# A decoder on one core: attended values unit by unit, the output product a slot earlier, the division behind the peak

## The chip, the core and the metric

The kernel runs on one core of a Trainium2 chip. The core has TensorE for matrix products, which writes its results to PSUM, and VectorE, ScalarE and GpSimd for the rest. Each engine works through its own list of instructions in order and waits on semaphores for the others; DMA queues move data beside them. The metric is the device time of one execution in microseconds (us), less is better.

## The reference

Thirty-two sequences of 128 tokens with 128 features pass through two decoder layers. Every step is `x = layernorm(x + step(x))`:

```
x = _layernorm(x + _L0_attn_ref(x, ...))                 # own attention, 16 heads of 64, causal
x = _layernorm(x + _L0_xattn_ref(x, ctx, mask, ...))     # cross attention, 16 heads of 8, masked
x = _layernorm(x + _L0_ffn_ref(x, ...))                  # 8 experts, top 2
x = _layernorm(x + _L1_attn_ref(x))                      # attention across the batch, by position
x = _layernorm(x + _L1_xattn_ref(x, ctx, ctx, ...))      # cross attention, 16 heads of 8, no mask
x = _layernorm(x + _L1_ffn_ref(x, ...))                  # 16 experts, top 1, limited places
```

The change concerns the two cross attentions. Each of them computes, for one sequence,

```
q, k, v = heads(x @ Wq + bq), heads(ctx @ Wk + bk), heads(ctx @ Wv + bv)
attn = softmax(where(mask, -1e18, q @ k.T / sqrt(8)))
out  = merge(attn @ v) @ Wo + bo
```

## The kernel before

`cross_attention_pass` runs twice, first with the mask (the masked pass) and later without it (the second pass). A sequence is a row of 128 tokens. The 16 heads of a row are taken in four units of four heads, so that a pass has 128 units, `u = 4 * row + g`; four rows are a quad. All four engines walk the same numbered slots `t`, each through a list of its own that is written out by hand in a `for t in range(FIRST, END)` loop: whatever stands in slot `t` of an engine's loop is put on its queue in that order. A slot stands for one unit.

The steps of a unit `u`, with the slot in which each is issued, are these. TensorE makes `scores(u)` in slot `u - 3` (line 516, in the masked pass a product with the mask before it, line 514). VectorE takes the maximum of each token and head over them, `peak(u)`, in the same slot (line 879). GpSimd spreads the negative maximum into the tile `less` in slot `u - 2` (line 771 with the mask, 774 without). TensorE makes the scores once more, turned, with `less` added to them, in slot `u` (`scores_turned`, lines 528 and 529, eight matmuls). ScalarE takes their exponential, `exp(u)` (line 644). TensorE multiplies with the values, `attend(u)` (line 543): four heads, each a product of 128 rows with 32 columns of weights in f32, which lands in its own 32 partitions of the bank `attended`. The profile counts eight matmul instructions for one `attend`, and writes a tile of the array beside each (128*32 here, 128*128 for the full array).

When the four units of a row are attended, the row goes through a second chain. ScalarE copies the bank (`attended`, line 649, slot 4r+4), TensorE turns it back (`turn_back`, line 553, end of slot 4r+5), VectorE divides by the sums of the exponentials (`divide`, lines 886 and 889, slot 4r+6), TensorE turns the result (`turn_att`, line 558, end of slot 4r+6), ScalarE and VectorE split it into a high and a low half (`att_high` line 654, `att_low` line 894, slot 4r+7), TensorE multiplies by the output weights (`out`, line 565 and the three lines of `more`), and VectorE adds the residual row and takes its statistics (`add`, lines 903, 905 and 908, slot 4r+8). The bank `misc` carries `turn_back`, `turn_att` and `out` of one row, and `turn_back` of a row waits until `add` of the row before has read it. The bank `attended` is filled by the units of a row only when the copy of the row before is done.

Beside this, eleven projection items a quad (`ctxT`, `k0` to `k3`, `xT`, `q0` to `q3`, `v`, lines 419 to 421 and 476) and the items of the expert routing (`rows`, `logits`, `ranks`) have slots of their own. GpSimd does `roots(n)` once per quad (the reciprocal root of the variances of four rows, lines 785 to 793), ahead of `less` of its slot, and sends rows to the experts by DMA (line 814). ScalarE's `norm` follows the roots, and in the second pass the `rows` item waits for it.

In TensorE's loop of the kernel before, the units are attended in pairs, at the end of every second slot. `out` stands in slot 4r+8 behind `scores(t + 3)`. In VectorE's loop `divide` stands first in its slot, ahead of `peak`.

Of the kernel before, what the change touches and what calls it, by code (L numbers as in the profile page):

```python
# [22 lines left out]
UNITS = 4  # L23
# [77 lines left out]
def cross_attention_pass(nc, tag, src, ctx_src, mask_src, dst, w, k, scale, mix):  # L101
# [3 lines left out]
    NU = B * UNITS  # L105
# [23 lines left out]
    with ExitStack() as ctx:  # L129
# [134 lines left out]
        def split_of(name):  # L264

            return names.index(name) + 1

        def row_at(t, late):
            row, rest = divmod(t - late, UNITS)
            return row if rest == 0 and 0 <= row < B else None  # L270
# [36 lines left out]
        def wait(eng, s, value):  # L307

            if value > 0:
                eng.wait_ge(s, value)  # L310
# [104 lines left out]
        def _(pe):  # L415
# [7 lines left out]
            def more(out, lh, ll, rh, rl):  # L423

                nc.tensor.matmul(out, lh, rl, start=False, stop=False, skip_group_check=True)
                nc.tensor.matmul(out, ll, rh, start=False, stop=False, skip_group_check=True)
                return nc.tensor.matmul(out, lh, rh, start=False, stop=True, skip_group_check=True)
# [74 lines left out]
            def scores(u):  # L502
                n, b, g = u // 16, u // 4 % 4, u % 4
                if u == 0:
                    pe.wait_ge(s_late, 16 * 4)
                if b == 0:
                    pe.wait_ge(s_low, highs_before(n, 6 + g) + 1)
                    pe.wait_ge(s_kb[n % 2][g], 64 * (n // 2 + 1))
                    if masked and g == 0:
                        pe.wait_ge(s_mask, n + 1)  # L510
                wait(pe, s_max, u - 1)
                out = scp[u % 2]
                if masked:
                    nc.tensor.matmul(out[:], identb[:], addmask[n % 2][:, b, :].unsqueeze(1).to_broadcast([P, HU, P]),
                                     start=True, stop=False, skip_group_check=True)
                nc.tensor.matmul(out[:], q[n % 2][:, g, b * S:(b + 1) * S],  # L516
                                 kblock[n % 2][:, g, b, :, :].rearrange("p j t -> p (j t)"),
                                 start=not masked, stop=True, skip_group_check=True).then_inc(s_S, 1)
# [14 lines left out]
            def attend(u):  # L533
                row, n, b, g = u // 4, u // 16, u // 4 % 4, u % 4
                if u == 0:
                    pe.wait_ge(s_ones, 2)
                if b == 0 and g == 0:
                    pe.wait_ge(s_v, n + 1)
                pe.wait_ge(s_exp, u + 1)
                if g == 0:  # L540
                    wait(pe, s_ev, row)
                for j in range(HU):
                    mm = nc.tensor.matmul(avp[W * j:W * j + W, g * P:(g + 1) * P], v[n % 2][:, b, 4 * g + j, :],
                                          pt[u % 3][:, j * P:(j + 1) * P], start=True, stop=True, skip_group_check=True)
                mm.then_inc(s_AV, 1)
# [14 lines left out]
            def out(row):  # L560
                if row == 0:
                    pe.wait_ge(s_wl, split_of("o"))
                    pe.wait_ge(s_obl, 1)
                pe.wait_ge(s_al, row + 1)
                nc.tensor.matmul(msc[:, P:2 * P], onesf[:], obp[:], start=True, stop=False, skip_group_check=True)
                more(msc[:, P:2 * P], attTh[row % 2][:], attTl[row % 2][:], wh["o"][:], wl["o"][:]).then_inc(s_O, 1)
# [14 lines left out]
                mm.then_inc(s_c, 1)  # L581

            for t in range(FIRST, END):
                if 0 <= t + LA < NU:
                    scores(t + LA)
                row = row_at(t, 8)
                if row is not None:
                    out(row)
                if t in slot_items:
                    item(*slot_items[t])  # L590
                if t == -6:

                    pe.wait_ge(s_vb, 1)
                    pe.wait_ge(s_stage["o"], 16)
                    nc.tensor.matmul(msc[:, 0:D], vbias_b[:], stage["o"][:], start=True, stop=True).then_inc(s_obp, 1)
                if 0 <= t < NU:
                    scores_turned(t)
                if 0 <= t - 1 < NU and (t - 1) % 2:
                    attend(t - 2)
                    attend(t - 1)  # L600
                for late, step in ((5, turn_back), (6, turn_att)):
                    row = row_at(t, late)
                    if row is not None:
                        step(row)
                if normed and t == 16 * (NQUAD - 1) + 20:
                    constant_products()
# [230 lines left out]
        def _(dve):  # L837
# [38 lines left out]
            def peak(u):  # L876
                dve.wait_ge(s_S, u + 1)
                wait(dve, s_less, u - NB + 1)
                nc.vector.tensor_reduce(negmax[u % NB][:], scp[u % 2][:].rearrange("p (h t) -> p h t", h=HU), AX.X, ALU.max,  # L879
                                        negate=True).then_inc(s_max, 1)  # L880

            def divide(row):
                i = row % 2
                dve.wait_ge(s_T4, row + 1)
                got = msc[:].rearrange("p (h d) -> p h d", d=W)
                nc.vector.reciprocal(recip[i][:], got[:, :, DH]).then_inc(s_rec, 1)
                dve.wait_ge(s_rec, row + 1)
                wait(dve, s_aT, row - 1)
                nc.vector.tensor_tensor(att[i][:], got[:, :, 0:DH], recip[i][:].unsqueeze(2).to_broadcast([P, H, DH]),
                                        ALU.mult).then_inc(s_att, 1)  # L890
# [168 lines left out]
            ins.then_inc(s_lb, 1)  # L1059
            split("k")  # L1060
            for t in range(FIRST, END):
                row = row_at(t, 6)
                if row is not None:
                    divide(row)
                if 0 <= t + LA < NU:
                    peak(t + LA)
                for late, step in ((7, att_low), (8, add)):
                    row = row_at(t, late)
                    if row is not None:
                        step(row)  # L1070
                if t in slot_items:
                    item(*slot_items[t])
                if t == FIRST:
                    for a in ("q", "v"):
                        split(a)
                if t == -12:
                    split("o")
                    dve.wait_ge(s_late, 16 * 4)
                    nc.vector.tensor_copy(vbias_b[:], vbias[:].to_broadcast([P, P])).then_inc(s_vb, 1)
                if t == -4:  # L1080
                    dve.wait_ge(s_obp, 1)
                    nc.vector.tensor_tensor(obias_v[:], obias[:], msc[:, 0:D], ALU.add).then_inc(s_ob, 1)
                if t == -2:
                    dve.wait_ge(s_obh, 1)
                    nc.vector.tensor_tensor(obp[32:33, :], obias_v[32:33, :], obh[32:33, :], ALU.subtract).then_inc(s_obl, 1)
                if t - 1 in pieces_at:
                    expert_low(pieces_at[t - 1])
                if t == 10:
                    b1_low()
                if t == 11 and planned:  # L1090
                    dve.wait_ge(s_rlate, NRL)
                    nc.vector.memset(one_e[:], 1.0)
                    nc.vector.tensor_scalar(ebase_b[:], ebase[:].to_broadcast([P, GMAX, E]), 1.0 / P, None, ALU.mult)\
                        .then_inc(s_base, 1)
                if t == 11 and not normed:
                    constant_low()
                if normed:
                    n = quad_at(t, 23)
                    if n is not None:
                        affine(n)  # L1100
                for late, step in ((RANK, place_of), (LOGIT + top + 3, gates)):
                    g = group_at(t, late)
                    if g is not None:
                        step(g)
                for i in range(top):
                    g = group_at(t, LOGIT + 1 + i)
                    if g is not None:
                        choose(g, i)
                for late, step in ((LOGIT + top + 1, less_peak), (LOGIT + top + 1, count_rows)):
                    g = group_at(t, late)  # L1110
                    if g is not None:
                        step(g)
# [1252 lines left out]
```

## Time and profile before

| what | value |
|---|---|
| median of three runs | 1493.72 us (1489.15 to 1496.82) |
| the profiled execution's own time | 1493.72 us |
| its span, first to last instruction | 1491.9 us |
| mean granted TensorE clock | 0.93 of full speed |
| busy, share of the span: TensorE matmul, VectorE, ScalarE, GpSimd | 80%, 75%, 66%, 60% |

The shares are means over stages with different limits: the own attention of the first layer fills the first 500 us or so, the masked cross pass lies around 550 to 835 us, the second cross pass around 1117 to 1364 us, and experts and the attention by position stand between and behind. What a change in the cross passes is worth is read from their own stretches. The weight loads of TensorE have a row of their own (PEld) beside its matmuls (PE).

### The profile page before, as it was taken

The numbers are of one execution on the slowest core, as the hardware profiler recorded it, in microseconds if no ns is written. First come the engines' busy times: TensorE is split into PE (matmuls) and PEld (weight loads), VectorE is DVE, ScalarE is ACT, GpSimd is POOL, SyncE is SP. The second block draws the span as 40 slices with busy tenths as digits, with TensorE's granted clock in tenths as the row PEclk, the third lists the DMA queues.
The fourth block names the chain that finished last, engine by engine and source line by source line (L and its number), as shares of the span: only waits on it lengthen the run. The fifth ranks groups of instructions, "written<-read, shape, count | busy, mean of one in ns | idle before, by whom it ended". The sixth has DMA issues, their size and how long they took to land. (4 is left out here: it accounts for less than half of the span.)

```text
span 1491.9 us, 38503 instructions
## 1 busy us (share of the span) xinstructions
PE 1194.6 (80%) x12855; PEld 868.3 (58%) x12923; DVE 1125.2 (75%) x2565; ACT 978.7 (66%) x2720; POOL 898.0 (60%) x995
## 2 busy tenths in 40 slices
PE   4999999999999869989887649982539989886690
PEld 2566666666666636656554539982416666564580
DVE  6999988989898357887887657762958788885574
ACT  3787887878788546767664349972637767664343
POOL 3766767777677355557778737773553434464364
PEclk9899999999999979999998769995969999998795
DMA  4344343433221042222210113345132222110424
GB/s 170 143 158 155 144 159 140 156 147 134 76 77 55 12 111 66 56 63 69 67 51 30 46 46 89 85 113 119 44 94 68 62 55 61 51 35 12 136 85 116
DMA packets 157044, 132.69 MB, mean 89 GB/s; under 512 B 61414, under 2 KB 114965, under 8 KB 156851
## 3 DMA queue, kind: packets, MB, share of 16 engines
q1 hardware_dynamic: 148852, 116.19, 25.2%
q0 software_dynamic: 6656, 11.94, 2.5%
q10 hardware_dynamic: 1344, 2.10, 0.6%
q8 instruction: 108, 1.77, 0.5%
q14 instruction: 84, 0.69, 0.2%
HBM read 45.52 MB, written 44.45 MB: 60 GB/s over the span
## 5 line engine op out<-in xcount | busy, mean ns | idle before, releaser
L1480 POOL TENSOR_TENSOR own_pn<-own_p,own_recip 128x512 f32<-128x512 f32 x128 | 133.4, 1042 | 129.1 <-DVE own_recip L1534 126.6
L879 DVE TENSOR_REDUCE cross_negmax<-cross_scores 128x4 f32<-128x512 f32 x256 | 174.6, 683 | 26.5 <-PE cross_scores L516 24.3
L1488 POOL TENSOR_TENSOR own_qk_sum<-own_straight,own_swapped 128x512 f32<-128x512 f32 x128 | 170.8, 1335 | 34.3 <-DMA own_swapped<-own_crossed 30.9
L1428 ACT ACTIVATE own_p<-own_scores,own_negmax 128x128 f32<-128x128 f32 x512 | 182.4, 376 | 7.0 <-DVE own_negmax L1540 6.9
L644 ACT ACTIVATE cross_pt<-cross_scoresT 128x512 f32<-128x512 f32 x256 | 152.0, 595 | 49.5 <-PE cross_scoresT L529 48.9
L771 POOL TENSOR_TENSOR cross_less<-cross_addmask,cross_negmax 128x512 bf16<-128x512 bf16 x128 | 134.5, 1066 | 65.7 <-DVE cross_negmax L879 41.0
L528 PE MATMUL cross_scoresT<-cross_identb,cross_less 128*128 128x128 bf16 x1024 | 144.0, 221 | 18.6 <-POOL cross_less L771 15.4
L774 POOL CAST cross_less<-cross_negmax 128x512 bf16<-128x512 f32 x128 | 78.7, 626 | 115.3 <-DVE cross_negmax L879 113.5
L529 PE MATMUL cross_scoresT<-cross_q,cross_kblock 128*128 128x128 f16 x1024 | 143.6, 221 | 0.0
L638 ACT ACTIVATE cross_high<-cross_proj,cross_low_bias,cross_low_rows 128x512 f16<-128x512 f32 x120 | 93.0, 776 | 66.4 <-PE cross_proj L421 64.6
L528 PEld LDWEIGHTS cross_scoresT<-cross_identb,cross_less 128*128 128x128 bf16 x1024 | 101.4, 100 | 44.4 <-POOL cross_less L771 24.0
L1421 ACT COPY own_pt<-own_turned 128x512 f32<-128x512 f32 x128 | 75.4, 589 | 75.2 <-PE own_turned L1333 72.1
L814 POOL DMA_INDIRECT slots<-mix_rows,cross_send x96 | 101.2, 1054 | 31.7 <-issue 18.6
L1896 POOL DMA_INDIRECT results<-mix0x_yo,mix0x_xg x80 | 94.1, 1176 | 41.2 <-issue 24.3
L529 PEld LDWEIGHTS cross_scoresT<-cross_q,cross_kblock 128*128 128x128 f16 x1024 | 101.2, 99 | 17.2 <-issue 1.1
L1428 ACT ACTIVATION_READ_ACCUMULATOR own_p<-own_scores,own_negmax 128x1 f32 x512 | 109.9, 215 | 0.0
L1324 PE MATMUL own_scores<-own_kh,own_ql 64*128 64x128 f16 x512 | 94.8, 221 | 18.2 <-issue 15.8
L516 PE MATMUL cross_scores<-cross_kblock,cross_q 128*128 128x512 f16 x256 | 98.5, 385 | 1.1 <-issue 0.7
L1325 PE MATMUL own_scores<-own_kl,own_qh 64*128 64x128 f16 x512 | 93.5, 218 | 0.0
L1326 PE MATMUL own_scores<-own_kh,own_qh 64*128 64x128 f16 x512 | 93.5, 218 | 0.0
L1540 DVE TENSOR_REDUCE own_negmax<-own_scores 128x4 f32<-128x512 f32 x128 | 86.9, 679 | 6.0 <-PE own_scores L1326 0.7
L1365 PE MATMUL own_attended<-own_pt,own_v 128*64 128x128 f32 x1024 | 84.2, 285 | 6.7 <-ACT own_attT L1452 4.6
(370 smaller groups left out, 4107.0 us busy)
## 6 DMA issues: line engine op xcount, KB each, us to landing
own_swapped<-own_crossed SPq DMA_DIRECT2D x256, 128.0 KB, 2.0
slots<-own_unused SPq DMA_DIRECT2D x76, 260.0 KB, 2.3
cross_kblock<-cross_krows SPq DMA_DIRECT2D x256, 32.0 KB, 1.9
cross_wstage<-in_mix_w SPq DMA_DIRECT2D x32, 256.0 KB, 3.1
mix0x_xg<-slots SPq DMA_DIRECT2D x40, 130.0 KB
cross_cin<-in_ctx SPq DMA_DIRECT2D x16, 256.0 KB
cross_xin<-after SPq DMA_DIRECT2D x16, 256.0 KB
mix1x_stage<-in_mix_w SPq DMA_DIRECT2D x16, 256.0 KB, 3.5
```

Source lines behind the costliest of these rows:

```text
L516: nc.tensor.matmul(out[:], q[n % 2][:, g, b * S:(b + 1) * S], kblock[n % 2][:, g, b, :, :].rearrange("p j t -> p (j t)"), start=not masked ...
L528: nc.tensor.matmul(o, less[u % NB][:, j, :], identb[:], start=True, stop=False, skip_group_check=True)
L529: mm = nc.tensor.matmul(o, kblock[n % 2][:, g, b, j, :], q[n % 2][:, g, b * S:(b + 1) * S], start=False, stop=True, skip_group_check=True)
L644: nc.scalar.activation(pt[u % 3][:], stp[u % 2][:], ACT.Exp, scale=scale).then_inc(s_exp, 1)
L771: ins = nc.gpsimd.tensor_tensor(less[u % NB][:], addmask[n % 2][:, b, :].unsqueeze(1).to_broadcast([P, HU, P]), shift, ALU.add)
L814: pool.indirect_dma_start(mix.slots, bass.IndirectOffsetOnAxis(ap=send[:, b, t:t + 1], axis=0), rows[:, t, b % RING, :], None, bounds_chec ...
L879: nc.vector.tensor_reduce(negmax[u % NB][:], scp[u % 2][:].rearrange("p (h t) -> p h t", h=HU), AX.X, ALU.max, negate=True).then_inc(s_max, 1)
L1324: nc.tensor.matmul(o, ql, kh, start=False, stop=False, skip_group_check=True)
L1428: ins = nc.scalar.activation(p[i][:, j, :], scp[i][:, j * P:(j + 1) * P], ACT.Exp, scale=1.0, bias=negmax[i][:, j:j + 1], accum_out=total[ ...
L1480: nc.gpsimd.tensor_tensor(pn[i][:], p[i][:], recip[i][:].unsqueeze(2).to_broadcast([P, HU, P]), ALU.mult)\
L1488: nc.gpsimd.tensor_tensor(qk_sum[f % NQS][:], straight[i][:], swapped[i][:], ALU.add).then_inc(s_qk, 1)
L1896: pool.indirect_dma_start(results, bass.IndirectOffsetOnAxis(ap=xg[j % NX][:, a, D:D + 1].bitcast(U32), axis=0), yo[j % NY][:, a, :], None ...
```

## The change

Three places in the two loops of `cross_attention_pass` change; no instruction is added or taken away, only the order in TensorE's and VectorE's lists. In TensorE's list every unit is attended by itself: the units with `u % 4` of 1, 2 and 3 at the end of slot `u + 1`, the first unit of a row at the head of slot `u + 2`, ahead of `scores`. `out` of a row moves from slot 4r+8, behind `scores`, to the end of slot 4r+7. In VectorE's list `divide` moves behind `peak` of the same slot.

```diff
             for t in range(FIRST, END):
+                if row_at(t, 2) is not None:
+                    attend(t - 2)
                 if 0 <= t + LA < NU:
                     scores(t + LA)
-                row = row_at(t, 8)
-                if row is not None:
-                    out(row)
                 if t in slot_items:
                     item(*slot_items[t])
...
                 if 0 <= t < NU:
                     scores_turned(t)
-                if 0 <= t - 1 < NU and (t - 1) % 2:
-                    attend(t - 2)
+                if 0 <= t - 1 < NU and (t - 1) % UNITS:
                     attend(t - 1)
-                for late, step in ((5, turn_back), (6, turn_att)):
+                for late, step in ((5, turn_back), (6, turn_att), (7, out)):
                     row = row_at(t, late)
                     if row is not None:
                         step(row)
...
             for t in range(FIRST, END):
-                row = row_at(t, 6)
-                if row is not None:
-                    divide(row)
                 if 0 <= t + LA < NU:
                     peak(t + LA)
-                for late, step in ((7, att_low), (8, add)):
+                for late, step in ((6, divide), (7, att_low), (8, add)):
                     row = row_at(t, late)
                     if row is not None:
                         step(row)
```

`LA` is 3, `UNITS` is 4 and `NU` is 128; `row_at(t, late)` is the row whose slot 4r + late is `t`, or None.

## Rows read from the trace of the kernel before

**Rows 1.** Stretches (masked, second pass): length, busy PE, PEld, DVE, ACT, POOL; clock, DMA.

```profile
550.80:833.40 282.60, 247.62 (x2970) 167.04 (x2968) 227.65 (x537) 186.62 (x364) 199.46 (x214) 0.98 0.21 58
1117.90:1363.70 245.80, 218.48 (x2823) 153.63 (x2822) 199.56 (x490) 170.41 (x323) 114.52 (x184) 0.99 0.19 52
```

**Rows 2.** TensorE's waits, masked pass (550 to 835): total us, times, longest.

```profile
PE cross_scoresT L528 <- POOL cross_less L771: 15.4, 15, 2.4
...
PE cross_misc L553 <- DVE cross_ysum L903: 3.6, 4, 2.1
```

**Rows 3.** TensorE's waits, second pass (1117 to 1364).

```profile
PE cross_misc L553 <- DVE cross_ysum L903: 4.8, 6, 1.4
PE cross_proj L479 <- ACT mix_rows L664: 4.0, 7, 0.6
...
PE cross_misc L565 <- DVE cross_attTl L894: 3.3, 9, 1.0
```

**Rows 4.** TensorE's timeline around one pair: start us, duration, instruction.

```profile
1180.82 0.22 PE L528 MATMUL cross_scoresT<-cross_identb,cross_less 128*128 128x128 bf16 x1
1180.87 0.22 PE L529 MATMUL cross_scoresT<-cross_q,cross_kblock 128*128 128x128 f16 x1
1181.02 0.65 PE L543 MATMUL cross_attended<-cross_pt,cross_v 128*32 128x128 f32 x16
1181.60 0.33 PE L558 MATMUL cross_misc<-cross_ident,cross_att 128*128 128x128 f32 x1
```

**Rows 5.** Timeline cut inside that pair, matmuls, then weight load; [idle before].

```profile
1181.27 0.40 PE L543 MATMUL cross_attended<-cross_pt,cross_v 128*32 128x128 f32 x8
...
1181.38 0.29 PE L543 MATMUL cross_attended<-cross_pt,cross_v 128*32 128x128 f32 x4
...
1181.60 0.14 PEld L558 LDWEIGHTS cross_misc<-cross_ident,cross_att 128*128 128x128 f32 x1 [0.20 <-issue]
```

**Rows 6.** TensorE's timeline in the first layer, into 128x64 tiles.

```profile
210.20 0.38 PE L1297 MATMUL own_misc<-own_wvh,own_xl 128*128 128x512 f16 x1
210.42 0.38 PE L1298 MATMUL own_misc<-own_wvh,own_xh 128*128 128x512 f16 x1
210.73 0.66 PE L1365 MATMUL own_attended<-own_pt,own_v 128*64 128x128 f32 x8
```

**Rows 7.** Instructions of the attend line, and its engine's idle time before them.

```profile
L543 PE MATMUL cross_attended<-cross_pt,cross_v x2048: 272/273/423, 553.7 to 1364.3; 128*32 128x128 f32 x187
...
  ACT cross_pt L644: 0.2, 1
```

**Rows 8.** Timeline around the roots, masked pass; one earlier wait first.

```profile
662.78 0.23 PE L528 MATMUL cross_scoresT<-cross_identb,cross_less 128*128 128x128 bf16 x1 [1.06 <-POOL cross_less L771]
...
693.69 0.18 DVE L908 BATCH_NORM_AGGREGATE cross_mv<-cross_stats 128x2 f32<-128x6 f32 x1
...
697.85 0.23 PE L528 MATMUL cross_scoresT<-cross_identb,cross_less 128*128 128x128 bf16 x1 [1.53 <-POOL cross_less L771]
...
700.18 0.23 PE L528 MATMUL cross_scoresT<-cross_identb,cross_less 128*128 128x128 bf16 x1 [0.45 <-POOL cross_less L771]
```

**Rows 9.** TensorE's timeline, scores and out, second pass.

```profile
1191.57 0.38 PE L516 MATMUL cross_scores<-cross_kblock,cross_q 128*128 128x512 f16 x1
1191.78 0.22 PE L565 MATMUL cross_misc<-cross_obp,cross_onesf 128*128 128x128 f16 x1
```

**Rows 10.** Timeline of VectorE, then TensorE, at a wait of turn_att.

```profile
1204.99 0.68 DVE L879 TENSOR_REDUCE cross_negmax<-cross_scores 128x4 f32<-128x512 f32 x1
1205.59 0.25 DVE L886 RECIPROCAL cross_recip<-cross_misc 128x16 f32<-128x16 f32 x1
...
1206.22 0.33 PE L558 MATMUL cross_misc<-cross_ident,cross_att 128*128 128x128 f32 x1 [0.83 <-DVE cross_att L889]
```

**Rows 11.** Weight loads' waits of turn_att, masked pass, then second.

```profile
PEld cross_misc L558 <- DVE cross_att L889: 7.7, 9, 1.6
...
PEld cross_misc L558 <- DVE cross_att L889: 8.7, 11, 1.9
```

## The prediction, made before the change ran

> **What bounds the kernel now.** I read first the busy time of each engine inside the two cross-attention passes, since the diff touches nothing else. From its first to its last attended row the masked pass takes 282.6 us and the second 245.8 us, TensorE is busy in 88% and 89% of that at nearly the full clock, VectorE in 81%, and both other engines in less [rows 1]. 128 units in each make 2.21 and 1.92 us a slot. So TensorE's own list sets the pace, and what it loses lies in its waits, which I read next; it stands idle 35.0 us of the first pass and 27.3 of the second [rows 1]. Large ones are the turned scores waiting for GpSimd's `less` (15.4 us, 15 times) [rows 2] and, in the second pass, `turn_back` waiting for the row sum and the `rows` item waiting for ScalarE [rows 3]. `attend`, which the change moves most, hardly ever waits: the 2048 matmuls of its line stood 0.2 us behind `exp` once [rows 7]. Last I read TensorE's timeline matmul by matmul around one pair of `attend`s. There the reader should look at start times, because the ends of matmuls are modelled.
>
> **Part 1: attend singly instead of in pairs.** The matmuls are the same; only their grouping changes. Turned-score matmuls start 0.05 to 0.06 us apart, but the first 128x32 group starts 0.15 us after the last of them. The four groups of a pair then run to a step of 0.11 us, and the full-array matmul behind starts 0.22 us after the last group, not 0.11 [rows 4, 5]. In that gap the weight load stands idle 0.20 us with nothing named that it waits for [rows 5]. So a pair takes 0.73 us from start to start, 0.67 more than the ordinary step, of which four groups are 0.44 and entering and leaving 0.23. The other pairs that wait for nothing agree within 0.01 us in both passes. The first layer's 128x64 tiles show the entry again: 0.31 us behind a 512-column matmul, where such matmuls follow each other in 0.22 [rows 6].
> The change makes two pairs a row into four singles, none beside another. `attend(4r)` goes to the head of slot 4r+2, behind `turn_back`; `attend(4r+2)` goes to the end of slot 4r+3, ahead of `out`. A single is 0.22 + 0.23 = 0.45 us, two are 0.90 against 0.67. No row shows a lone unit, so the bounds: 0.09 if only the entry is a price and the gap behind is the last group's own stream; 0.23 if all of it is; nothing at all only if a switch next to the f32 transposes of `turn_back` were free. I take 0.23, as both sides of the pair show their part. Two extra switches a row, 64 rows in two passes: 128 x 0.23 = **+29.4 us** of TensorE work.
> The Trainium skill, TensorEngine Tiling (Array Packing), Key Properties, says that a change of tiling mode drains TensorE while a change of tile alone does not, which speaks against this change, and the rows agree in kind. TensorE: Matmul & The Clock Gate of the Trainium skill (Step-by-step, Drain) gives about 128 cycles for the last column to come through, by which an estimate at 2.4 GHz is 53 ns a switch and 6.8 us in all, and the sum below would be -2.5 us.
>
> **What of it is hidden.** Extra work counts only where TensorE doesn't wait anyway.
> (a) Masked pass, once per four rows: the `roots` on GpSimd hold `less` up, so that the turned scores start 4.2 us after the last variance and wait 1.53 us [rows 8]. Seven such waits are 1.06 us [rows 8] to 2.4 us [rows 2]. Between the k3 item that starts this chain and the wait there are now three singles (1.35) where there was one pair (0.67): 0.68 hidden. In four of the seven the next unit waits for GpSimd too (0.45 us here) [rows 8], and gives 0.22 back. Together 3 x 0.68 + 4 x 0.46 = -3.9.
> (b) Second pass: the same chain ends in the `rows` item, which waits 4.0 us in 7 times [rows 3], 0.57 each; it takes in a row's whole 0.46: -3.2.
> (c) `turn_back` waits for the row sum 4 and 6 times, 3.6 and 4.8 us [rows 2, 3]; each takes in up to a row's 0.46 if VectorE is late by work of its own, 10 x 0.46 = -4.6; the other bound is 0, if the row sum is late because TensorE is.
>
> **Part 2: out moves from behind scores(t+3) to the end of the slot before.** The cover between `turn_att` and `out` loses one `scores` and gains one single. In the second pass that is 0.21 us [rows 9] against 0.45, so each of 9 waits of 3.3 us in all [rows 3] shortens by 0.23: -2.1. In the masked pass `scores` has two such matmuls, about 0.43, so nothing changes. `scores(4r+7)` now queues behind single and `out`, some 0.7 us late, and `peak`, `less` and the turned scores behind it; it has three slots until these are due, over 5 us, so I put it at 0.
>
> **Part 3: divide behind peak.** `divide` was first in its VectorE slot; now `peak` (0.60 us start to start) stands ahead of it [rows 10]. Its result is what `turn_att` waits for, and behind `turn_att` stand the next scores and items. TensorE or its weight load already waits there 9 times in the masked pass and 11 in the second [rows 11]. There the result is 0.60 later and TensorE itself arrives 0.23 later (two singles for a pair): 20 x 0.37 = +7.4; in the other 44 rows the result lies ready when TensorE comes, and I count nothing. On the other side `peak` starts earlier, so `less` does: the four of the 15 waits [rows 2] that are neither behind `roots` nor next to it, 2.9 us, may go. Net **+4.5**, between -2.9 and +7.4. ScalarE, GpSimd and the DMA queues (SP's and GpSimd's) keep their lists, and no step that moves issues a DMA. `attend(4r)` at the head of its slot has `scores(t+3)` queued behind it and waits for `exp` of two slots before and for the copy that `turn_back`, just ahead of it, has waited for already: 0.
>
> **Sum.** 29.4 - 3.9 - 3.2 - 4.6 - 2.1 + 4.5 = +20.1 us: 9.4 in the masked pass (14.7 - 3.9 - 1.8 + 0.4) and 10.7 in the second (14.7 - 3.2 - 2.8 - 2.1 + 4.1). The profiled execution took 1493.72 us, 1.8 above its span, and is itself the median of the runs. So 1513.8, rounded **1514 us**.
>
> **The rivals.**
> *The waits take nearly all of it.* The two passes hold 62 us of waits; if the bound there is really the chain over VectorE and GpSimd, the 128 switches fit in. For: 25 waits on these engines in [rows 2, 3]. Against: `less` holds 15 of 128 slots, and most of the added switches lie elsewhere. With only the 0.09 of the entry as price, 11.5 - 13.8 + 4.5 = +2: about 1496 us, no measurable change. The drain estimate of the skill's page lies on this side.
> *Faster.* The switch costs nothing, because leaving the tile mode overlaps with the load of the next weights; then the single `attend(4r)` fills the `roots` waits (0.22 in 3 of them, 0.7), the out cover is worth 2.1, earlier `peak`s 2.9, and no `turn_att` waits longer as `peak` fits in the slack: -5.7, 1488 us. It decides if a switch is under about 0.04 us. The 0.15 us entry in every pair speaks against it.
> *The turn_att wait spreads.* If TensorE, held by the later `divide`, sends `scores` late, the next `peak` and the next `divide` are late too, and all 64 rows pay 0.37 instead of 20: +23.7 for +4.5, so 1533 us. That 44 rows have no such wait now speaks against it.
>
> **Chances.** Forecast 0.70, waits take it 0.16, faster 0.08, spread 0.06. 0.5% is 7.5 us, about what a measurement of this kernel can tell from no change. The forecast and the spread are slower by more than that, but for a tail of the forecast with more waits hidden (0.02): slower 0.74, same 0.18, faster 0.08. The range goes from the second case (1496) to the forecast with little hidden: 29.4 + 7.4 - 5 = +32, 1526, and some of the spread: **1496 to 1528**.
>
> **What would show it.** The 128x32 groups come as eight instructions, each taking 0.50 us from the last full-array start to the next; the lone ones behind `turn_back` and ahead of `out` are the test of 0.23. The masked pass takes about 292 us, the second 256. Waits for `less` fall to about 10 us, those of `turn_att` on `divide` come in more rows and are longer. If the passes are as long as before with fewer waits, the second case holds; if a single takes 0.35 us or less, the price of the switch is wrong; if `exp` appears as what `attend` waits for, I missed a chain.

## The result: 25.7 us slower

The changed kernel takes 1518.41 us in the median (1517.28 to 1519.37, four runs) against 1492.76 us (1489.15 to 1496.82, four runs) beside it: a ratio of 1.0172, with a 95% interval of 1.0152 to 1.0191. That is 25.7 us more, where 20 were forecast.

The busy time of the same two stretches of the kernel after, from the first turned score to the last attended row, in the columns of [rows 1]:

```profile
548.70:845.70 297.00, 261.48 (x2970) 162.81 (x2968) 229.52 (x536) 184.95 (x364) 201.08 (x215) 0.98 0.21 56
1136.30:1393.70 257.40, 231.21 (x2831) 148.15 (x2829) 201.41 (x491) 168.72 (x324) 113.92 (x185) 1.00 0.18 49
```

The masked pass is 14.4 us longer (297.0 for 282.6) and the second 11.6 (257.4 for 245.8): 26.0 together, as much as the whole change in the medians. (The spans of the two profiled executions, 1523.2 and 1491.9 us, differ by 31.3; the other 5.3 lie outside the passes, which the change does not touch.) The second number to read is TensorE's busy time: it grew by 13.9 and 12.7 us with the same matmuls. Its idle time hardly moved: 35.5 us for 35.0, and 26.2 for 27.3. The added switches are in the busy time, because the profile models where a matmul ends, and the waits that were to hide a part of them came back at other places.

TensorE's timeline of the kernel after, second pass, at two single units (start, duration, instruction), one behind turned scores and one behind `turn_back`:

```profile
1216.03 0.22 PE L528 MATMUL cross_scoresT<-cross_identb,cross_less 128*128 128x128 bf16 x1
1216.09 0.22 PE L529 MATMUL cross_scoresT<-cross_q,cross_kblock 128*128 128x128 f16 x1
1216.23 0.43 PE L543 MATMUL cross_attended<-cross_pt,cross_v 128*32 128x128 f32 x8
1216.59 0.39 PE L516 MATMUL cross_scores<-cross_kblock,cross_q 128*128 128x512 f16 x1
...
1217.91 0.61 PE L553 MATMUL cross_misc<-cross_ident,cross_turned 128*128 128x128 f32 x4
1218.45 0.42 PE L543 MATMUL cross_attended<-cross_pt,cross_v 128*32 128x128 f32 x8
1218.81 0.39 PE L516 MATMUL cross_scores<-cross_kblock,cross_q 128*128 128x512 f16 x1
```

Read the starts, not the durations. From the last turned score to the next full-array matmul a single unit takes 0.50 us (1216.09 to 1216.59); the pair took 0.73 [rows 4]. So two singles are 0.90 us beyond the ordinary steps and a pair 0.67: the 0.23 us. Behind `turn_back` the unit starts 0.54 us after the first of four transposes (0.45 where scores follow them), and the next matmul comes 0.36 later: the same price there. The weight load behind the first single shows the gap that [rows 5] showed behind the pair:

```profile
1216.59 0.10 PEld L516 LDWEIGHTS cross_scores<-cross_kblock,cross_q 128*128 128x128 f16 x1 [0.20 <-issue]
```

TensorE's waits in the kernel after (us in total, times, longest), first the masked pass (547 to 848 us), which answers to [rows 2]:

```profile
PE cross_scoresT L528 <- POOL cross_less L769: 13.5, 13, 2.2
PE cross_misc L558 <- DVE cross_att L887: 10.3, 9, 2.4
...
PE cross_misc L553 <- DVE cross_ysum L901: 2.9, 3, 1.3
```

and the second pass (1134 to 1395), which answers to [rows 3]:

```profile
PE cross_misc L558 <- DVE cross_att L887: 8.9, 11, 2.0
PE cross_proj L479 <- ACT mix_rows L662: 5.6, 7, 0.8
...
PE cross_misc L553 <- DVE cross_ysum L901: 3.1, 6, 1.1
PE cross_misc L565 <- DVE cross_attTl L892: 1.9, 5, 1.1
PE cross_misc L553 <- ACT cross_turned L647: 1.0, 4, 0.3
```

Waits for `less` (15.4 before), for the row sum (3.6 and 4.8) and for `attTl` in the second pass (3.3) did shrink. The wait of the `rows` item, which the prediction had shrink by 3.2 us, grew from 4.0 to 5.6. `turn_att`'s wait for `divide` grew: it was 5.2 us in 6 waits and 5.8 in 8 in the same stretches of the kernel before, and is now 10.3 in 9 and 8.9 in 11. One of them, VectorE's list first and then TensorE:

```profile
1220.14 0.69 DVE L877 TENSOR_REDUCE cross_negmax<-cross_scores 128x4 f32<-128x512 f32 x1
1220.74 0.25 DVE L884 RECIPROCAL cross_recip<-cross_misc 128x16 f32<-128x16 f32 x1
1221.02 0.29 DVE L887 TENSOR_TENSOR cross_att<-cross_misc,cross_recip 128x128 f32<-128x128 f32 x1
...
1221.36 0.33 PE L558 MATMUL cross_misc<-cross_ident,cross_att 128*128 128x128 f32 x1 [0.56 <-DVE cross_att L887]
```

`peak` at 1220.14 is what now stands ahead of the division. `turn_back` had sent its last transpose before 1218.45, so the division's input was there long before VectorE came to it.

### The profile page after: what moved, and what is told of

Same layout as the page of the kernel before. It is cut to its first block and busy times, and to the rows that moved or that the text cites. A ratio compares the mean times of both kernels' runs of the same rounds, so it can differ in the third digit from the quotient of the medians.

```text
span 1523.2 us, 38571 instructions
## 1 busy us (share of the span) xinstructions
PE 1238.2 (81%) x12923; PEld 858.1 (56%) x12923; DVE 1131.8 (74%) x2565; ACT 975.5 (64%) x2720; POOL 899.5 (59%) x995
## 5 line engine op out<-in xcount | busy, mean ns | idle before, releaser
L528 PE MATMUL cross_scoresT<-cross_identb,cross_less 128*128 128x128 bf16 x1024 | 143.6, 221 | 17.1 <-POOL cross_less L769 13.5
L529 PEld LDWEIGHTS cross_scoresT<-cross_q,cross_kblock 128*128 128x128 f16 x1024 | 101.0, 99 | 19.2 <-issue 0.8
L543 PE MATMUL cross_attended<-cross_pt,cross_v 128*32 128x128 f32 x2048 | 109.8, 287 | 0.5 <-ACT cross_pt L642 0.3
```

Of the source, the lines that this page charges most:

```text
L528: nc.tensor.matmul(o, less[u % NB][:, j, :], identb[:], start=True, stop=False, skip_group_check=True)
L529: mm = nc.tensor.matmul(o, kblock[n % 2][:, g, b, j, :], q[n % 2][:, g, b * S:(b + 1) * S], start=False, stop=True, skip_group_check=True)
```

## The experiments

Two theories stood against each other: that the time comes from entering and leaving the 32-column tiles (the switch theory), and that it comes from `out` and `divide` standing later in their lists (the order theory). Each kernel differs from the kernel before only in what its diff shows. A ratio is against the kernel before on the same chip, with its 95% interval. Where busy and idle time of TensorE are given for a run, they are those of the two passes together in its profile, from the first turned score to the end of the last `attend`; the kernel before has 467.1 us busy and 61.6 idle.

**Units apart, nothing else.**

```diff
+                if row_at(t, 2) is not None:
+                    attend(t - 2)
                 if 0 <= t + LA < NU:
                     scores(t + LA)
...
-                if 0 <= t - 1 < NU and (t - 1) % 2:
-                    attend(t - 2)
+                if 0 <= t - 1 < NU and (t - 1) % UNITS:
                     attend(t - 1)
```

> Only the attended units are taken apart; out and divide stay where they were before. Switch theory (each entry into and exit from the 32-column tiles costs TensorE about 0.23 us, two more of them in each of 64 rows): 29.4 us more work, of which waits hide 8 to 14, so +15 to +21 us. Order theory (the time comes from out and divide standing later in their lists, not from the tiles): within 4 us of the kernel before.

Measured: 1511.26 us against 1493.43, ratio 1.0116 (1.0078 to 1.0154): 17 us. This is the larger part of the change, with `out` and `divide` where they were. The order theory has no place for it. TensorE is busy 28.4 us longer with the same matmuls, near the 29.4 of the switches, and idle 10.9 us less.

**Out alone.**

```diff
-                row = row_at(t, 8)
-                if row is not None:
-                    out(row)
...
-                for late, step in ((5, turn_back), (6, turn_att)):
+                for late, step in ((5, turn_back), (6, turn_att), (7, out)):
```

> Only out moves, to the end of slot 4r+7; the units stay in pairs, so out loses the cover of scores (0.43 us masked, 0.22 in the second pass) and gains no single unit. Switch theory: the 16 and 9 rows whose weight load already waits for att_low pay that cover, 6.9 + 2.0, less what turn_back then waits less: +3 to +9 us. Order theory: out and divide together carry most of the 25 us, so +10 us or more here or in the next run.

Measured: 1498.56 us against 1493.43, ratio 1.0038 (1.0023 to 1.0052): 5 to 6 us. The wait of `out` in the masked pass (545 to 850 us) shows the lost cover; it was 8.2 us in 11 waits in the kernel before:

```profile
PE cross_misc L565 <- DVE cross_attTl L891: 14.6, 18, 1.9
```

**Divide alone.**

```diff
-                row = row_at(t, 6)
-                if row is not None:
-                    divide(row)
                 if 0 <= t + LA < NU:
                     peak(t + LA)
-                for late, step in ((7, att_low), (8, add)):
+                for late, step in ((6, divide), (7, att_low), (8, add)):
```

> Only divide moves behind peak; the units stay in pairs. Switch theory: 20 rows in which turn_att waits already get the result 0.60 us later, 12 us, less 2.9 us of waits for less that may go: +5 to +12 us. Order theory: +12 us or more, spread over more rows.

Measured: 1501.31 us against 1493.43, ratio 1.0054 (1.0037 to 1.0070): about 8 us. TensorE's wait for the division in the masked pass (545 to 850) and in the second pass, 6.9 and 6.5 us before:

```profile
PE cross_misc L558 <- DVE cross_att L889: 12.8, 12, 2.0
...
PE cross_misc L558 <- DVE cross_att L889: 12.0, 12, 2.2
```

The waits grew by 11.4 us, near 20 x 0.60. The four waits for `less` that an earlier `peak` was to remove did not go: 14.9 us in 15 waits, for 15.4 in 15.

**Half the switches.**

```diff
-                if 0 <= t - 1 < NU and (t - 1) % 2:
+                if 0 <= t - 1 < NU and (t - 1) % UNITS == 1:
                     attend(t - 2)
+                if 0 <= t - 1 < NU and (t - 1) % UNITS:
                     attend(t - 1)
```

> The first two units of a row stay a pair, the third and the fourth are taken apart: one more switch a row in place of two; out and divide as before. Switch theory: 14.7 us more work and about half of what the run with all units apart shows, +6 to +12 us. Order theory: within 3 us of the kernel before.

Measured: 1502.87 us against 1493.43, ratio 1.0055 (1.0034 to 1.0075): 8 us, half of the 17. One switch more per row costs half of two: TensorE is busy 14.4 us longer and idle 6.0 less.

**A needless product with 32 columns, and with 128.** It stands ahead of every fourth `scores`, in the bank that `scores` then overwrites:

```diff
                 out = scp[u % 2]
+                if u % 4 == 3:
+                    nc.tensor.matmul(out[0:W, 0:1], identb[:, 0:W], identb[:, 0:1], start=True, stop=True, ...)
```

with `out[:, 0:1]` and `identb[:]` in the second of the two kernels.

> The kernel before, with one needless bf16 product of 32 columns of weights by one moving column added ahead of every fourth scores; its result is overwritten by scores, so nothing else changes. Switch theory: 64 more entries and exits of 0.23 us, 14.7 us, of which a third to a half is hidden: +7 to +12 us, and in the trace 0.2 us or more between the matmuls around it than for the full-array one. Rival (a short product next to others costs only its own time): within 3 us of the kernel before.

> The same needless product with all 128 columns of weights, so that the array keeps its full form. Switch theory: 64 times 0.06 to 0.1 us, +1 to +5 us, clearly less than the 32-column one. Rival: the same time as the 32-column one.

Measured: 1497.86 us with 32 columns, ratio 1.0037 (1.0022 to 1.0052), and 1495.77 us with 128, ratio 1.0017 (1.0000 to 1.0035), against 1491.91. The first is less than the 7 to 12 us expected, and the intervals overlap, so the times don't tell the two apart. TensorE's timeline does, with the matmul ahead, the needless one and the `scores` behind it, of the kernel with 32 columns:

```profile
1183.44 0.22 PE L531 MATMUL cross_scoresT<-cross_q,cross_kblock 128*128 128x128 f16 x1
1183.59 0.18 PE L514 MATMUL cross_scores<-cross_identb 128*32 128x1 bf16 x1
1183.70 0.39 PE L518 MATMUL cross_scores<-cross_kblock,cross_q 128*128 128x512 f16 x1
```

and of the one with 128:

```profile
1186.68 0.22 PE L531 MATMUL cross_scoresT<-cross_q,cross_kblock 128*128 128x128 f16 x1
1186.74 0.17 PE L514 MATMUL cross_scores<-cross_identb 128*128 128x1 bf16 x1
1186.77 0.38 PE L518 MATMUL cross_scores<-cross_kblock,cross_q 128*128 128x512 f16 x1
```

From the turned score to `scores` it is 0.26 us in tiles and 0.09 us in the full array, for the same one moving column. So 0.17 us is the price of the form alone, with no f32 in it. 64 times that is 11 us of TensorE work. The medians differ by 2.1 only, and the profiles show where the rest went. TensorE is busy 10.4 us longer with 32 columns and 1.6 with 128, and idle 6.0 us less with 32 and 0.5 with 128: `out`, which follows in the same slot, waits 5.4 us in the masked pass and 2.0 in the second, for 8.2 and 4.0 before and 7.9 and 3.6 with 128.

**Four units at a time**, which needs a fourth buffer for the exponentials. First that buffer alone:

```diff
-        pt = many("pt", 3, [P, HU * P])
+        pt = many("pt", 4, [P, HU * P])
...
-                wait(act, s_AV, u - 2)
-                nc.scalar.activation(pt[u % 3][:], stp[u % 2][:], ACT.Exp, scale=scale).then_inc(s_exp, 1)
+                wait(act, s_AV, u - 3)
+                nc.scalar.activation(pt[u % 4][:], stp[u % 2][:], ACT.Exp, scale=scale).then_inc(s_exp, 1)
```

> The kernel before with four buffers for the exponentials in place of three, as the next run needs them. Both theories: within 3 us of the kernel before, as attend and exp hardly wait for these buffers.

Measured: 1493.25 us against 1491.91, ratio 1.0013 (0.9994 to 1.0031): no change that can be told. Then with the units in fours:

```diff
-                if 0 <= t - 1 < NU and (t - 1) % 2:
-                    attend(t - 2)
-                    attend(t - 1)
+                if 0 <= t - 1 < NU and (t - 1) % UNITS == UNITS - 1:
+                    for u in range(t - UNITS, t):
+                        attend(u)
```

> With four buffers, all four units of a row are attended together at the end of slot 4r+4: one entry and exit a row in place of two. Switch theory: 14.7 us less work of TensorE, of which 4 to 10 us show where TensorE sets the pace: -4 to -10 us. Rival (an even spread of units is worth more than switches): TensorE's list becomes uneven, exp and the copy of the bank come late, and it is slower by 3 us or more.

Measured: 1499.37 us, ratio 1.0049 (1.0031 to 1.0067): 7 us slower, against what the switch theory expected. A group of four does take less, 1.16 us from the last turned score to the next `scores` where two pairs took 1.46 (0.23 of the difference is the switch, the rest an ordinary step):

```profile
1184.63 0.22 PE L529 MATMUL cross_scoresT<-cross_q,cross_kblock 128*128 128x128 f16 x1
1184.78 1.08 PE L543 MATMUL cross_attended<-cross_pt,cross_v 128*32 128x128 f32 x32
1185.79 0.39 PE L516 MATMUL cross_scores<-cross_kblock,cross_q 128*128 128x512 f16 x1
```

But the pair that stood between `turn_back` and `turn_att` is gone from there. TensorE's waits of that kernel in the masked pass (550 to 845), 8.2 and 6.9 us in the kernel before:

```profile
PE cross_misc L565 <- DVE cross_attTl L894: 12.6, 16, 1.5
PE cross_misc L558 <- DVE cross_att L889: 12.1, 10, 2.6
```

In the second pass `turn_att` waits 12.1 us too, for 6.5 before. The saved work was also the cover of the row's chain, and the waits grew by more than it: TensorE is busy 9.6 us less and idle 17.5 more. The lost cover is not the only cause. No `attend` stands between `turn_att` and `out` in either order, and `out` waits longer too. ScalarE shows a second one, in the masked pass:

```profile
ACT cross_pt L644 <- PE cross_attended L543: 20.0, 18, 3.4
```

With the units in fours `exp` waits for `attend` to free a buffer, 20.0 us in 18 waits, and 13.2 in 18 in the second pass; with the fourth buffer and the units in pairs it never does. A fifth buffer was not tried, so what fours would bring without that wait stays open.

**Units apart and out moved; out and divide moved.** The diffs are those above, two at a time.

> Units apart and out at the end of slot 4r+7, divide first as before. Switch theory: with a single unit (0.45 us) between turn_att and out, the move of out costs nothing in the masked pass and gives about 2 us in the second, so the same as the units apart alone, +14 to +19 us. If the parts simply add up: +17 and +6, so +23 us.

> Out and divide moved, units in pairs. Switch theory: the waits of turn_att and of out grow as in the two runs of each alone, +10 to +15 us, so about half of the whole change and without any of its added switches. If the late divide and the lost cover share their waits: +8 us, no more than divide alone.

Measured: 1514.43 us against 1493.42, ratio 1.0145 (1.0109 to 1.0181), and 1506.61 us, ratio 1.0089 (1.0056 to 1.0122): 21 and 13 us. The parts add up in both within the intervals: 17 + 6 and 6 + 8. That `out` costs nothing beside single units is not borne out, though the intervals of the units alone and of this run overlap. TensorE's wait of `out` in the masked pass is 4.9 us with the units apart alone and, with `out` moved too,

```profile
PE cross_misc L565 <- DVE cross_attTl L892: 10.6, 14, 1.7
```

**Out one item later instead.**

```diff
-                row = row_at(t, 8)
-                if row is not None:
-                    out(row)
                 if t in slot_items:
                     item(*slot_items[t])
+                row = row_at(t, 8)
+                if row is not None:
+                    out(row)
```

> The other way round: out goes one item later, behind the item of slot 4r+8, pairs and divide as before. By the price of a lost cover, 0.65 us more cover should take most of the 11 us of waits for att_low away: -3 to -8 us. Rival: add is then late, and turn_back and the roots behind it wait as long: within 3 us, or slower.

Measured: 1488.71 us against 1493.42, ratio 0.9976 (0.9957 to 0.9995): 3 to 5 us faster. TensorE's waits of this kernel in the masked pass (545 to 850):

```profile
PE cross_misc L553 <- DVE cross_ysum L903: 6.0, 5, 2.1
PE cross_misc L565 <- DVE cross_attTl L894: 5.9, 8, 1.4
```

The wait of `out` fell from 8.2 to 5.9 us, and that of `turn_back` for the row sum rose from 3.6 to 6.0. So the cover came, and a part of what it saved came back at `turn_back`, as the rival had it. The profiled execution took 1493.31 us, no less than the kernel before, so these waits do not show where the 3 to 5 us of the other runs lie.

**And `turn_att` later too**, from the end of slot 4r+6 to behind `scores` of slot 4r+7:

```diff
+                row = row_at(t, 7)
+                if row is not None:
+                    turn_att(row)
                 if t in slot_items:
                     item(*slot_items[t])
...
-                for late, step in ((5, turn_back), (6, turn_att)):
+                for late, step in ((5, turn_back),):
```

> As the run with out behind the item, and turn_att one scores later too, at the head of slot 4r+7. Cover theory: the waits of turn_att for divide (about 13 us before) shrink by 0.2 to 0.4 us each in some 20 rows, while out has 0.65 us to spare: -5 to -10 us against the kernel before. Rival: the whole row chain is late by as much and the wait comes back at out, at turn_back or at the roots: no better than the run with out alone, -2 to -5 us.

Measured: 1489.21 us against 1494.20, ratio 0.9982 (0.9965 to 1.0000): not told apart from the run with `out` alone. The wait of `turn_att` fell from 6.9 to 2.7 us in the masked pass and from 6.5 to 1.4 in the second. Others took over: `out` waits 8.1 us in the masked pass, 5.9 in the run with `out` alone, and `scores`, which this order puts ahead of `turn_att`, waits 3.3 and 2.8 us for `peak`, where it did not before. The wait for `less` in the masked pass rose from 15.4 to

```profile
PE cross_scoresT L528 <- POOL cross_less L774: 17.4, 17, 2.4
```

so the rival held: the chain was late further on.

## Why the prediction held, and where its terms were off

**The price of a switch.** The forecast took 0.23 us from the two sides of a pair; single units show 0.23 in both new places, half the added switches cost half the time, and a needless product shows 0.17 between its two forms. A change of tiling mode drains TensorE and a change of tile does not, says the Trainium skill, TensorEngine Tiling (Array Packing), Key Properties; the trace agrees as far as it goes, since groups of different tiles follow each other in 0.11 us [rows 5] and only the way in and out has a gap; what TensorE does in the gap it does not show. The 53 ns estimated from TensorE: Matmul & The Clock Gate of the Trainium skill (Step-by-step, Drain) was too small by four: the measured 0.23 us counts both ends, about 0.09 in and 0.14 out, and the measurement decides.

**What of it is hidden.** For the units alone the forecast's terms give 29.4 - 3.9 - 3.2 - 4.6 = 17.7 us, and 17 were measured. TensorE's idle time fell by 10.9 us, where the three terms have 11.7, but it fell in other waits than those named, so this agreement is luck. In that run the waits for `less` in the masked pass went from 15.4 us to 14.0, that of the `rows` item rose by 1.5, and the row-sum waits of `turn_back` went from 3.6 and 4.8 us to 5.4 and 3.9. In their place `out` waited 4.9 and 1.4 us for 8.2 and 4.0, and `turn_att` 5.4 and 4.8 for 6.9 and 6.5, which these terms do not count. In the whole change the terms came out so:

| TensorE's waits, us | before | after | forecast of the change |
|---|---|---|---|
| turned scores for `less`, masked pass | 15.4 | 13.5 | -6.8 (3.9 by term (a), 2.9 by part 3) |
| `rows` item for ScalarE, second pass | 4.0 | 5.6 | -3.2 |
| `turn_back` for the row sum, both | 8.4 | 6.0 | -4.6 |
| `out`, second pass | 3.3 | 1.9 | -2.1 |
| `turn_att` for `divide`, both | 11.0 | 19.2 | +7.4 |

The forecast has the waits fall by 9.3 us in sum and the work grow by 29.4. The idle time fell by 0.6, and the busy time grew by 26.6: the miss lies in the waits and not in the price of the switch. No term named the first matmuls of the projection items, which waited 7.5 us for their inputs in the two passes before and 1.0 after.

Term (b) failed in its sign. It gave the `rows` item a row's whole 0.46 us more of cover, but just ahead TensorE waits for `less` behind the same `roots` (0.25 us before and 0.30 after in the case below), and from there to the item one unit stands where a pair stood. Before, then after:

```profile
1188.35 0.23 PE L528 MATMUL cross_scoresT<-cross_identb,cross_less 128*128 128x128 bf16 x1 [0.25 <-POOL cross_less L774]
...
1188.90 0.65 PE L543 MATMUL cross_attended<-cross_pt,cross_v 128*32 128x128 f32 x16
1190.63 0.44 PE L479 MATMUL cross_proj<-cross_ident,mix_rows 128*128 128x128 f32 x2 [0.61 <-ACT mix_rows L664]
...
1210.93 0.23 PE L528 MATMUL cross_scoresT<-cross_identb,cross_less 128*128 128x128 bf16 x1 [0.30 <-POOL cross_less L772]
...
1211.48 0.42 PE L543 MATMUL cross_attended<-cross_pt,cross_v 128*32 128x128 f32 x8
1213.21 0.55 PE L479 MATMUL cross_proj<-cross_ident,mix_rows 128*128 128x128 f32 x3 [0.82 <-ACT mix_rows L662]
```

Each of the seven waits grew by the 0.22 us that a single unit is shorter than a pair, in the run with the units apart too. Term (a) had the direction and not the size: at the wait of 1.53 us in [rows 8] 1.24 are left, where 0.68 were to go, and the next unit's 0.45 became 0.67, as worked out. So the waits for `less` did not fall to 10 us.

**Out.** As the price of the move this step failed: forecast as -2.1 us, it cost 5 to 6 alone and, as the difference of two runs whose intervals overlap, about 4 beside the single units, where the wait of `out` in the masked pass went from 4.9 to 10.6 us. The forecast compared the cover with that of the kernel before (`scores` lost, single gained) and found it equal or better. But the single stands between `turn_att` and `out` wherever `out` goes; it was part 1 that had gained it, and what the move itself does is to lose `scores`. For the whole change the term nearly holds: the waits of `out` are 7.8 us for 7.6 in the masked pass and 1.9 for 3.3 in the second.

**Divide.** Net +4.5 was forecast between -2.9 and +7.4; alone it costs 8, and as a last step behind the two others 4 to 5 (25.7 - 21, of runs whose intervals overlap). The waits of `turn_att` grew by 8.2 us in the whole change, near the 7.4 worked out; the 2.9 us back from `less` did not come in the run of `divide` alone.

**ScalarE at nothing.** `turn_back` waits more often for the copied bank, 4 times and 1.0 us in the second pass, and never before in that stretch. It was put at 0. The runs with all units apart and with half of them have it too, with `out` in its old place, so it belongs to the units: behind the turned scores of slot 4r+4, whose `exp` ScalarE does ahead of the copy, one unit stands where a pair stood, and TensorE comes to `turn_back` sooner.

Of the rivals, that the waits would take nearly all of it falls with the 17 us of the units apart, and the faster one with its own condition, a switch under 0.04 us. The wait of `turn_att` did spread, but from 14 to 20 of TensorE's waits, not to 64 rows. What stays open is why the waits for the row sum and those of the projection items shrank as they did: the idle time of TensorE is nearly the same sum before and after, made up differently.

## What to carry to other kernels

Before products in small tiles are moved about in a list, count how often the list enters and leaves their form, and read that price from start times, since the busy time counts it as work. Fewer switches are not a gain by themselves: in the fours the work that was taken out of a place had covered a wait there, and the work that was put off kept buffers full. Where a step waits on a chain, ask of each reordering which work is left between the trigger and the wait, begin behind the last place where the engine waits for the same chain, and say for each piece of cover which of the moves gains or loses it.

## What was not expected of the hardware

A product of one moving column costs TensorE 0.03 us beyond the ordinary step in the full array and 0.20 in a 32-column tile between full-array matmuls, so that the entry and the exit outweigh the product. The same entry shows with bf16 weights (0.15 us) as with f32 ones (0.14 to 0.15), and behind f32 transposes, where about 0.09 us are added to their own step of 0.11.
